# Gate rows 2 to 7 in three passes of split operands

**Profiler page.** How to read it: one execution, slowest core, us unless ns; L and a number is a source line. 1 busy time by engine, 2 the same in 40 slices (tenths; PEclk the granted TensorE clock), 3 DMA queues, 4 the chain that set the end, 5 groups by cost and what they waited for, 6 DMA issues and landing times.

```text
span 397.9 us, 8979 instructions
## 1 busy us (share of the span) xinstructions
PE 378.5 (95%) x3416; PEld 338.0 (85%) x3416; DVE 300.5 (76%) x562; ACT 220.3 (55%) x399; POOL 168.0 (42%) x145
## 2 busy tenths in 40 slices
PE   8999999999999999999999999999899999999994
PEld 7889987897997899799889979988788889989893
DVE  4676898689689968978996897899757468574545
ACT  5998688445455354545535464484537456373550
POOL 1024204582474458247445834716280265140313
PEclk9999999999999999999999999999999999999998
DMA  7656010110001001001100100210000001001011
GB/s 240 216 178 231 25 53 2 28 53 3 15 24 41 0 28 53 0 5 27 47 0 26 53 0 7 103 52 2 0 2 2 0 2 53 2 1 54 2 53 53
DMA packets 9320, 17.25 MB, mean 43 GB/s; under 512 B 1360, under 2 KB 3792, under 8 KB 8912
## 3 DMA queue, kind: packets, MB, share of 16 engines
q1 hardware_dynamic: 9296, 16.92, 12.9%
HBM read 14.82 MB, written 2.10 MB: 43 GB/s over the span
## 4 chain that ended last, share of the span: by engine, by line
PE 49%; POOL 15%; issue 14%; DVE 12%; ACT 8%; POOLq 1%; DVEq 0%; ACTq 0%
PE bank L625 10%; PE bank L632 10%; PE bank L472 9%; PE bank L413 5%; POOL rr L1615 4%; POOL rn L1590 3%; PE bank L344 2%; DVE work_c L1321 2%; POOL rnm L1619 2%; PE bank L557 2%; PE bank L574 2%; POOL x1b L1605 2%; DVE work_a L1269 1%; ACT x L894 1%; POOL rsA L1594 1%
## 5 line engine op out<-in xcount | busy, mean ns | idle before, releaser
L1131 ACT ACTIVATE hid<-bank,B 128x512 f32<-128x512 f32 x32 | 22.0, 688 | 30.0 <-PE bank L625 29.7
L632 PE MATMUL bank<-W2h,hidh 128*128 128x256 f32 x128 | 36.4, 285 | 1.6 <-DVE hidl L1173 1.6
L632 PE MATMUL bank<-W2l,hidh 128*128 128x256 f32 x128 | 35.9, 280 | 0.0
L632 PE MATMUL bank<-W2h,hidl 128*128 128x256 f32 x128 | 35.8, 280 | 0.0
L1321 DVE TENSOR_TENSOR work_c<-bank,Mask 128x512 f32<-128x512 f32 x48 | 30.2, 681 | 7.2 <-PE bank L557 6.4
L1173 DVE TENSOR_TENSOR hidl<-hid,hidh 128x512 fp32r<-128x512 f32 x32 | 22.4, 718 | 16.9 <-ACT hidh L1133 16.8
L1585 POOL TENSOR_TENSOR cTl<-cT,cTh 128x512 fp32r<-128x512 f32 x8 | 10.2, 1276 | 43.5 <-ACT cTh L814 43.5
L894 ACT ACTIVATE x<-x1b,nmB,rsB 128x256 f32<-128x256 f32 x16 | 8.7, 593 | 34.6 <-POOL nmB L1597 34.6
L632 PEld LDWEIGHTS bank<-W2h,hidh 128*128 128x128 f32 x128 | 24.1, 188 | 3.8 <-DVE hidl L1173 2.2
L625 PE MATMUL bank<-x2Th,W1h 128*128 128x512 f32 x64 | 25.9, 404 | 0.0
L625 PE MATMUL bank<-x2Th,W1l 128*128 128x512 f32 x64 | 25.1, 393 | 0.0
(11 more groups left out here) (233 smaller groups left out, 1383.1 us busy)
## 6 DMA issues: line engine op xcount, KB each, us to landing
work_c<-in_x_feat SPq DMA_DIRECT2D x8, 256.0 KB, 3.4
cT<-in_c_feat SPq DMA_DIRECT2D x8, 256.0 KB, 2.9
xres<-in_x_tok SPq DMA_DIRECT2D x8, 256.0 KB, 2.6
W<-in_w SPq DMA_DIRECT2D x2, 1024.0 KB, 6.4
xTp<-in_x_feat SPq DMA_DIRECT2D x7, 256.0 KB, 2.7
out_rows<-xo SPq DMA_DIRECT2D x3, 512.0 KB, 2.6
work_b<-in_rope SPq DMA_DIRECT2D x1, 1024.0 KB, 5.9
out_rows<-xo SPq DMA_DIRECT2D x4, 128.0 KB, 1.9
```

Of the source, the lines that this page charges most:

```text
L632: last = mm(down_out(n, t), h[:, f % HR, t * P:(t + 1) * P], w, start=f == 0 and m == 0 and (t % 2 == 0 or not whole), stop=f == NF - 1 an ...
L1131: activation(hid[:, f % HR, :], bank[up_bank(n, f)][:], ACT.Gelu, bias=B1[:, f:f + 1]).then_inc(s_h, 1)
```

**Old kernel.**

| what | before |
|---|---|
| median of 3 runs | 400.16 us (399.58 to 400.18) |
| profiled execution, its span | 399.74 us, 397.9 us |
| granted TensorE clock, mean | 0.996 |
| busy: TensorE, VectorE | 95%, 76% |
| busy: ScalarE, GpSimd | 55%, 42% |
| load of one 256 KB input `work_c<-in_x_feat`, median from issue to landing | 3.4 us |

**Task.**

```python
q = _swish((x @ Wq).reshape(b, t, H, K))
k = _swish((x @ Wk).reshape(b, t, H, K))
v = (x @ Wv).reshape(b, t, H, V)
f = jax.nn.log_sigmoid((x @ Wf).reshape(b, t, H, M)) / GATE_LOGIT_NORMALIZER
s = 1.0 - jnp.exp(f)
o = _gsa_recurrence(q, k, v, s, f, scale=K ** (-0.5))
```

**Modification.** Six new tiles hold the upper and lower parts of two inputs and of the gate weight. Rows 2 to 7 go through the existing three-pass `project`; rows 0 and 1 stay. VectorE writes all upper parts, and the lower parts of the weight and of rows 2 and 3; GpSimd writes the lower parts of rows 4 to 7. The loads of inputs 4 to 7 now wait for the lower part of input n - 2. Two semaphores are taken out: a wait of TensorE on one of two consecutive ScalarE results, and a counter that is merged with another.

```diff
@@
+    xg = [tuple(over(f"xg{n}{part}", [P, KK, T], F32R, "work_c", (4 + 2 * n + m) * PACK) for m, part in enumerate("hl"))
+          for n in range(2)]
+    Wf2 = [over("Wf" + part, [P, KK, D], F32R, "work_c", (8 + n) * PACK) for n, part in enumerate("hl")]
@@ sync
-                if n >= 2:
+                if 2 <= n < 4:
                     sp.wait_ge(s_zp, n - 1)
+                if n >= 4:
+                    sp.wait_ge(s_xgl, n - 3)
@@ tensor
             def forget(n):
-                pe.wait_ge(s_xT[n % 2], 16 * (n // 2 + 1))
                 if n >= 2:
                     pe.wait_ge(s_mz, n - 1)
                     pe.wait_ge(s_az, n - 1)
+                    pe.wait_ge(s_wf, 2)
+                    pe.wait_ge(s_xgl, n - 1)
+                    project(logit_bank(n), xg[n % 2], Wf2, s_zp)
+                    return
+                pe.wait_ge(s_xT[n % 2], 16 * (n // 2 + 1))
@@ tensor, b_scores
-                    pe.wait_ge(s_qxP, i + 1)
@@ vector
+            def gate_upper(n):
+                dve.wait_ge(s_xT[n % 2], 16 * (n // 2 + 1))
+                after(dve, s_zp, n - 1 if n >= 4 else 0)
+                v.tensor_copy(xg[n % 2][0][:], xT[n % 2]).then_inc(s_xgh, 1)
+
+            def gate_lower(n):
+                split_lower(xg[n % 2][1][:], xT[n % 2], xg[n % 2][0][:], s_xgh, n - 1, s_xgl)
@@ vector
             split_lower(Wv2[1][:], Wv, Wv2[0][:], s_pwh, 3, s_pwl)
+            v.tensor_copy(Wf2[0][:], Wf).then_inc(s_wf, 1)
...
             v.tensor_tensor(f_all[:, 0, :], f_all[:, 0, :], e_all[:, 0, :], ALU.subtract).then_inc(s_f, 1)
+            gate_upper(2)
+            gate_lower(2)
+            split_lower(Wf2[1][:], Wf, Wf2[0][:], s_wf, 1, s_wf)
             split_lower(fl[:], f_all[:, 0, :], fh[:], s_fh, 1, s_fl)
@@ vector
             forget(1)
+            gate_upper(3)
+            gate_lower(3)
             a_mask(0)
+            gate_upper(4)
             forget(2)
+            gate_upper(5)
             scale_rv()
             forget(3)
             a_softmax(0)
             a_decayed(0)
             forget(4)
             a_sum(0)
+            gate_upper(6)
             scale_wo()
             a_weights(0)
             forget(5)
+            gate_upper(7)
             forget(6)
@@ gpsimd
             pool.wait_ge(s_half, 5)
+            gate_lower(4)
             split_lower(xTp2[1], xTp, xTp2[0], s_xph, 2, s_xpl)
+            gate_lower(5)
             pool.wait_ge(s_ln, 2)
             pool.wait_ge(s_mz, 2)
             pool.wait_ge(s_pa, 1)
             f_kept(1)
+            gate_lower(6)
             f_split(1)
+            gate_lower(7)
             split_lower(cT2[1], cT, cT2[0], s_cTh, 1, s_cTl)
```

More of the change, by code:

```diff
@@ L180, in decoder_kernel @@
     s_Vp0 = sem("value_windows_cleared")
+    s_wf, s_xgh, s_xgl = sem("w_forget_parts"), sem("gate_x_upper"), sem("gate_x_lower")
     s_qp, s_kp, s_vp, s_zp = sem("q_psum"), sem("k_psum"), sem("v_psum"), sem("z_psum")
@@ L204, in decoder_kernel @@
     s_gz, s_gt, s_gate = sem("gate_z"), sem("gate_tanh"), sem("gate")
-    s_qxTp, s_kxTp, s_qxT, s_qxP, s_kxT = sem("qxT_psum"), sem("kxT_psum"), sem("qxT"), sem("qxP"), sem("kxT")
+    s_qxTp, s_kxTp, s_qxT, s_kxT = sem("qxT_psum"), sem("kxT_psum"), sem("qxT"), sem("kxT")
     s_Stp, s_St = sem("state_psum"), sem("state")
@@ L219, in decoder_kernel @@
     s_bnF, s_mvF, s_rsF, s_xo = sem("bnF"), sem("mvF"), sem("rsF"), sem("xo")
-    s_vf = sem("varF_eps")
     def logit_bank(n):
@@ L961, in b_qxT @@
                 for par in range(2):
-                    last = activation(qxP[:, :, :, par, :].rearrange("p g c t -> p (g c) t"), qp, ACT.Copy,
+                    activation(qxP[:, :, :, par, :].rearrange("p g c t -> p (g c) t"), qp, ACT.Copy,
                                       scale=Parity[:, par:par + 1])
-                last.then_inc(s_qxP, 1)
                 activation(qxT[:], bank[b].rearrange("p (g c t) -> p g c t", g=KK, c=NC)[:, :, 1, :],
@@ L1676, in _, with gate_lower @@
             g.tensor_copy(DecayWr[:], DecayW[:]).then_inc(s_dw, 1)
+            def gate_lower(n):
+                split_lower(xg[n % 2][1], xT[n % 2], xg[n % 2][0], s_xgh, n - 1, s_xgl)
             pool.wait_ge(s_half, 5)
+            gate_lower(4)
             split_lower(xTp2[1], xTp, xTp2[0], s_xph, 2, s_xpl)
+            gate_lower(5)
             pool.wait_ge(s_ln, 2)
@@ L1695, in ffn_rstd @@
                 pool.wait_ge(s_mvF, 4 * (n + 1))
-                rstd(rsF[:], mvF[:, :, 1], Eps, 4, s_vf, s_rsF, n)
+                rstd(rsF[:], mvF[:, :, 1], Eps, 4, s_va, s_rsF, B + n)
             i = B - 1
@@ L1713, in _ @@
                 pool.wait_ge(s_mvF, 4 * (NT - 1) + t + 1)
-                rstd(rsF[:, t:t + 1], mvF[:, t:t + 1, 1], Eps, 1, s_vf, s_rsF, NT - 1 + t)
+                rstd(rsF[:, t:t + 1], mvF[:, t:t + 1, 1], Eps, 1, s_va, s_rsF, B + NT - 1 + t)
 def shape_constants():
```

**Effect.** The edit cost 1.2% of the run time.

| what | before | after |
|---|---|---|
| median | 400.17 us (399.58 to 400.45, 4 runs) | 405.0 us (403.96 to 405.14, 4 runs) |
| ratio, 95% interval | | 1.0123 [1.0103, 1.0143] |
| profiled execution, its span | 399.74 us, 397.9 us | 403.96 us, 402.1 us |
| granted TensorE clock, mean of the profiled execution | 0.996 | 1.0 |
| TensorE busy | 378.5 us (95%) | 377.1 us (94%) |

The kernel is 4.8 us slower. TensorE has 1.4 us less to do, yet between 20 and 30 us it now stands for 3.6 us, where it stood 0.5.

The account below looks back on a forecast made before the run. TensorE's in-order list, meeting the first softmax without slack, was taken to set the time and keep the shift: 400.2 + 2.1 (late softmax) - 0.6 (two later rows) - 0.1 (dropped waits) = 401.6 us, range 399.2 to 403.2.

Parts of the forecast that it names:

- the softmax and TensorE's list meet without slack, so time saved ahead of this point is worth nothing: Opening, 10 to 45 us: softmax arrives as TensorE finishes gate rows 4 and 5; four rows saved before only lengthen TensorE's wait.
- each row in three passes saves 0.32 us of TensorE: Rows 2 to 7 on TensorE: full-precision row paces 1.73 us, twelve split passes 1.41; 1.9 us for six rows.
- the softmax comes 1.5 to 2.8 us late: First attention's softmax on VectorE, queued behind the pieces for rows 3, 4 and 5, starts 1.5 to 2.8 us after 23.18.
- the load of input 5 landing near 22.4 us: Load starts near 19 us, takes the median 3.4, lands near 22.4; its cast holds VectorE before the value-weight scaling.
- 4.2 us of added VectorE work, some of it in idle time, delays the softmax: Ahead of the softmax on VectorE: five casts at 0.42 us, three subtractions at 0.69; some falls into idle time.
- GpSimd's four subtractions fit into its idle time, and rows 6 and 7 give back 0.6 us: GpSimd's subtractions fit its long idle stretches; the two later rows on TensorE give back 2 x 0.32 = 0.6 us.
- the two removed waits are worth a tenth or two: Dropped semaphore waits save a tenth or two of a us; 0.1 us in the sum.

**Why the direction was right and the size too small.**

**Main cause.** VectorE works its list in order, and the change puts the cast of input 5 into it ahead of work that does not need input 5: the scaling of the value weight and the first attention's softmax. The load of that input lands at 24.05 us, so VectorE, ready at 21.25 us, stands 2.82 us, the softmax begins at 27.12 instead of 23.18 us, and TensorE, which works in order too, stands 2.6 us before gate row 5 and 1.8 us before the softmax's transposes. The kernel before with this wait added and nothing else takes 403.07 instead of 399.64 us (+3.4); the changed kernel with the scaling put before the cast, so that it fills the wait, falls from 405.0 to 401.63 us, and its profiled execution by 2.3 us, as much as its softmax came earlier. The Trainium skill ("Perfetto Trace Analysis", the part on the Tensor Engine instruction) says that ScalarE, VectorE and GpSimd execute strictly in the order of their queues; the trace agrees, with three operations that lack nothing waiting 2.82 us.

**Step: the softmax and TensorE's list meet without slack, so time saved ahead of this point is worth nothing.** Right. With rows 2 and 3 alone in three passes, 0.6 us less for TensorE, the kernel takes 399.75 against 399.64 us.

**Step: each row in three passes saves 0.32 us of TensorE.** Right: the three-pass product of row 7 with the projection behind it paces 2.84 instead of 3.14 us.

**Step: the softmax comes 1.5 to 2.8 us late.** This is the term that was mis-sized. It measured 3.94 us (27.12 instead of 23.18), and the reason lies in one step of it, the load of input 5 landing near 22.4 us. It was issued at 18.81 us, as forecast, but took 5.24 us, not the profile's median of 3.4: three weights of 256 KB were issued just before it on the same queue. Issued ahead of them, in a run of its own, it took 2.67 us and landed at 21.96. In the kernel before, too, this one load took 4.3 us from its issue at 20.55, more than the median. Of the 3.94 us, 1.24 were there before the wait (gate minimum of row 2 at 20.57 instead of 19.33 us), the wait and the cast behind it raised this to 4.48 (the first scaling operation at 24.41 instead of 19.93), and an operation that ran shorter and idle time that went away gave 0.54 back. In the forecast's own sum, 3.94 in place of 2.1 gives 403.4 us; what is missing to 405.0 lies in the steps that follow.

**Step: 4.2 us of added VectorE work, some of it in idle time, delays the softmax.** The 3.3 us of it that belong to the weight and rows 2 and 3 cost nothing: with these rows alone in three passes the kernel takes 399.75 us and the softmax begins at 23.08. With all rows, and the scaling before the cast, 2.0 us over the kernel before remain, and the softmax still comes 1.6 us late (24.78). Of these, 1.27 were there when the scaling began (21.20 instead of 19.93 us), behind the pieces of row 3 and the cast of input 4, and 0.34 are the cast of input 5. A subtraction of the scaling took 1.71 instead of 0.69 us there, but the operation ahead of it 0.24 instead of 1.05.

**Step: GpSimd's four subtractions fit into its idle time, and rows 6 and 7 give back 0.6 us.** Wrong for row 6. Its cast is behind the softmax's sum on VectorE, its lower part ends on GpSimd at 33.97 us, and TensorE waits 0.81 us for it, more than twice the 0.32 it saves. Row 7 gives back its 0.3, so that the two together lose 0.2.

**Step: the two removed waits are worth a tenth or two.** Not seen: the profiled execution is 3.77 us late at 52.64 us and 3.84 at 260.70.

**Left out of the forecast: the clock.** The profiled execution of the changed kernel kept the full clock and took 403.96 us, 4.2 more than that of the kernel before; its three other executions had a mean granted clock of 0.987 to 0.988 and took 404.96 to 405.14, about 1 us longer. Where the clock fell was seen in another run with a mean of 0.988: with input 5 loaded earlier but TensorE still standing 0.90 and 1.78 us, it was 0.50 from 31 to 34 us, where 16 products took 2.08 instead of 1.16 us, and 0.83 between 290 and 300 us. By the timeline these falls cost 0.6 and 0.8 us, and the kernel took 404.47 us; with constant products put into the idle time the first fall was gone, and it took 402.88. For the changed kernel itself the same filling gave 403.91 instead of 405.0 us, with overlapping intervals. Executions of one kernel can differ as much without the clock: the changed kernel with the scaling before the cast took 400.92 to 402.47 us at 0.998 to 1.0. So of the 4.8 us about 3.9 are the late softmax and 0.35 the pause told next; that the remaining 0.6 are the clock is likely, not shown.

**Open.** In the profiled executions the shift is 3.84 us at 260.70 us and 4.19 at 306.61. The difference arises at one place: at 291.28 us VectorE stands 0.42 us, where the kernel before has 0.05, ahead of a small operation of a layer norm, and the profile shows nothing that it waits for. The pause is there in every profiled run with all six rows in three passes, and not with rows 2 and 3 alone or in the kernel before with the wait added; its cause was not tried.

**What to carry to other kernels.**

On an engine that works in order, an operation that waits for a load belongs behind everything that does not need that load: swapping two neighbours was worth 3.4 us here by the medians (405.0 to 401.63) and 2.3 by the profiled executions, more than the whole 1.9 us that the change could save. Before sizing such a wait, look at what is issued just before the load on its queue, and at what that very load took: the median over the kernel was 3.4 us, this load took 4.3 before the change and 5.24 after. And time taken from an engine counts only after the last point where it waits for another: four of the six faster rows stood ahead of such a point, and what two of them saved (0.6 us) did not show in the time at all.

**What the runs showed of the hardware that was not expected.**

VectorE and GpSimd hold each other up. The subtraction that centres the value weight (128x512, both inputs in SBUF) took 0.69 us in the kernel after the change, where no GpSimd operation ran beside it, and 1.71 to 1.74 us in the three runs where a GpSimd subtraction of 128x512 overlapped it; the cast of input 7 took 0.82 instead of 0.42 us beside one. They look not slowed but held until GpSimd is done: in all three runs the long subtraction ended 0.55 us after the GpSimd one, and each of the seven casts that took 0.47 to 0.82 us ended 0.28 to 0.29 us after it. The kernel after, timeline of GpSimd and of VectorE around that cast:

```profile
34.38 1.30 POOL L1657 TENSOR_TENSOR fl<-f_all,fh 128x512 fp32r<-128x512 f32 x1 [0.42 <-ACT fh L822]
```

```profile
34.54 0.68 DVE L1189 TENSOR_SCALAR f_all<-bank 128x512 f32<-128x512 f32 x1
35.14 0.82 DVE L1201 CAST xg1h<-work_c 128x512 fp32r<-128x512 f32 x1
```

The gate minimum in front of the cast reads a PSUM bank and kept its 0.68 us beside the same GpSimd operation. The Trainium skill ("GPSIMD Engine Reference", Specifications) says that the two engines share their SBUF interfaces, with contention from VectorE instructions in a two-port mode or with two SBUF inputs. The subtraction has two SBUF inputs and agrees with that; in which mode the cast ran no run here shows. So moving work to an idle GpSimd was not free for VectorE here.

The granted clock of TensorE fell to 0.50 for some 3 us after two idle stretches of 0.90 and 1.78 us with 1.7 us of products between them, and in the profiled execution of the change stayed at 1.0 through idle stretches of 2.56, 1.78 and 0.81 us: a stall of this kind cost the clock in one execution and not in another.
